# State recurrence of a gated SSM layer: the square sum computed as a polynomial in the reciprocal norm

## What was changed

State w is no longer kept for each step. What is kept is X(t) = w(t) M, the bare d(t), and |d(t)|^2, which ScalarE now forms for a whole chunk. As w(t+1) = r(t) X(t) + d(t+1), the next square sum is q(t+1) = r(t)^2 |X(t)|^2/64 + r(t) 2 X(t).d(t+1)/64 + |d(t+1)|^2/64 + eps. VectorE computes |X|^2, X.d, 1/q(t) (which is r(t)^2) and `known`, the sum of the first and the last term; GpSimd adds the middle term in an instruction of its own and takes the power. w itself is made later, 128 tokens at a time (`token_states`), from X, d and r, which three DMAs for each quarter of a chunk bring to the token layout instead of one. The layer norm's powers of the next chunk ride in the second column of the power of a step instead of standing alone.

```diff
-            def square_sum(i, t):
-                wait_for(dve, "w_ready", CT, i, t + 1)
-                w_eps = dw[0:B, t, CE:CD + S]
-                V.scalar_tensor_tensor(out=wq[:], in0=w_eps, scalar=1.0 / S, in1=w_eps, op0=ALU.mult, op1=ALU.mult,
-                                       accum_out=q[:]).then_inc(s["q_ready"], 1)
+            def inner_products(i, t):
+                X, d = x_at(t), (t + 1) % CT
+                at = slice((t + 1) % 2, (t + 1) % 2 + 1)
+                wait_for(dve, "q_ready", CT, i, t + 1)
+                V.reciprocal(rr[:], q).then_inc(s["rr_ready"], 1)
+                V.scalar_tensor_tensor(out=products[:, 0, :], in0=X, scalar=1.0 / S, in1=X, op0=ALU.mult, op1=ALU.mult,
+                                       accum_out=xx[:, at])
+                V.scalar_tensor_tensor(out=products[:, 1, :], in0=X, scalar=2.0 / S, in1=dw[0:B, d, CD:CM2],
+                                       op0=ALU.mult, op1=ALU.mult, accum_out=xd[:, at]).then_inc(s["xd_ready"], 1)
+                wait_for(dve, "xd_ready", CT, i, t + 2)
+                wait_for(dve, "rr_ready", CT, i, t + 2)
+                V.scalar_tensor_tensor(out=known[:, at], in0=xx[:, at], scalar=rr[:], in1=dw[0:B, d, CC:CD],
+                                       op0=ALU.mult, op1=ALU.add).then_inc(s["known_ready"], 1)

             def even_step(i, t):
...
-                V.scalar_tensor_tensor(out=dw[0:B, t, CD:CM], in0=dw[0:B, before, CM:CM2], scalar=r,
-                                       in1=dw[0:B, t, CD:CM], op0=ALU.mult, op1=ALU.add).then_inc(s["w_ready"], 1)
-                square_sum(i, t)
                 wait_for(dve, "p_ready", PAIRS, i, t // 2 + 1)
-                V.scalar_tensor_tensor(out=dw[0:B, t, CM:SLOT], in0=scanP[0:B, 0:2 * S], scalar=r,
-                                       in1=dw[0:B, t, CM:SLOT], op0=ALU.mult, op1=ALU.add
-                                       ).then_inc(s["rest_ready"], 1)
+                V.scalar_tensor_tensor(out=dw[0:B, t, CM2:SLOT], in0=scanP[0:B, 0:2 * S], scalar=r_at(t - 1),
+                                       in1=dw[0:B, t, CM2:SLOT], op0=ALU.mult, op1=ALU.add).then_inc(s["x_ready"], 1)
+                next_d(i, t + 1)
+                wait_for(dve, "x_ready", CT, i, t + 1)
+                inner_products(i, t)

-            def odd_step(i, t):
...
-                V.scalar_tensor_tensor(out=dw[0:B, t, CD:CM], in0=dw[0:B, before, CM:CM2], scalar=r,
-                                       in1=dw[0:B, t, CD:CM], op0=ALU.mult, op1=ALU.add).then_inc(s["w_ready"], 1)
-                square_sum(i, t)
-                V.transpose(wT[0:32, 0:S], dw[:, t, CD:CM]).then_inc(s["wT_ready"], 1)
...
-                V.scalar_tensor_tensor(out=dw[0:B, t, CM:CM2], in0=dw[0:B, before, CM2:SLOT], scalar=r,
-                                       in1=dw[0:B, t, CM:CM2], op0=ALU.mult, op1=ALU.add).then_inc(s["a_ready"], 1)
+            def odd_first(i, t):
...
+                V.scalar_tensor_tensor(out=x_at(t), in0=dw[0:B, t - 1, CM2:CM], scalar=r_at(t - 1),
+                                       in1=dw[0:B, t, CM:SLOT], op0=ALU.mult, op1=ALU.add).then_inc(s["x_ready"], 1)
+
+            def odd_second(i, t):
+                wait_for(dve, "x_ready", CT, i, t + 1)
+                V.transpose(wT[0:32, 0:S], x_at(t, 32)).then_inc(s["wT_ready"], 1)
+                inner_products(i, t)
...
                 for t in range(CT):
-                    if F:
-                        (odd_step if t % 2 else even_step)(i, t)
+                    scan = F and (i < LAST or t < CT - 1)
+                    if scan and t % 2:
+                        odd_first(i, t)
...          (the heavy work's piece of step t, as before)
+                    if C and t == V_TOKENS_LATE:
+                        token_states(i - 1, NQ - 1)
+                    if F and t in tokens_at:
+                        token_states(i, tokens_at.index(t))
+                    if scan:
+                        (odd_second if t % 2 else even_step)(i, t)
...
+            def token_states(c, q):
+                wait_for(dve, W_IN[q], 48, c, 48)
+                V.scalar_tensor_tensor(out=wtok[:, q, S + CD:TR0], in0=wtok[:, q, 0:S], scalar=wtok[:, q, TR0:TR0 + 1],
+                                       in1=wtok[:, q, S + CD:TR0], op0=ALU.mult, op1=ALU.add
+                                       ).then_inc(s["token_done"], 1)
...
-            def step(i, t):
+            def step(i, t, parts):
+                wait_for(pool, "known_ready", CT, i, t + 1)
+                wait_for(pool, "r_ready", CT, i, t)
+                nc.gpsimd.tensor_scalar(q, r_at(t - 1 if t else -1), xd[:, t % 2:t % 2 + 1], known[:, t % 2:t % 2 + 1],
+                                        ALU.mult, ALU.add).then_inc(s["q_ready"], 1)
...
                 wait_for(pool, "q_ready", CT, i, t + 1)
-                nc.gpsimd.tensor_tensor(dw[0:B, t, CR:CR + 1], q[:], minus_half[0:B, 0:1],
-                                        ALU.pow).then_inc(s["r_ready"], 1)
...
+                elif rides and "S" in parts:
...
+                    ins = nc.gpsimd.tensor_tensor(scalars[:, r:b + 1:b - r], scalars[:, 0:a + 1:a],
+                                                  minus_half[:, 0:2], ALU.pow)
+                else:
+                    ins = nc.gpsimd.tensor_tensor(r_at(t), q, minus_half[0:B, 0:1], ALU.pow)
+                ins.then_inc(s["r_ready"], 1)
```

More of the change, by code:

```diff
@@ L34 @@
 PAIRS = CT // 2
-CR, CE, CD, CM, CM2, SLOT = 0, 1, 2, 2 + S, 2 + 2 * S, 2 + 3 * S
+CC, CD, CM2, CM, SLOT = 0, 1, 1 + S, 1 + 2 * S, 1 + 3 * S
+TR0, TR, TOKEN = 1 + 2 * S, 2 + 2 * S, 3 + 2 * S
+RR = 1
+LN0 = RR + CT + 1
 OUT = [f"out{j}" for j in range(NJ)]
@@ L71 @@
 V_CONV = (3, 4, 5, 6, 7, 8, 9, 10, 11, 12, 13, 14, 17, 18, 19, 20)
+V_TOKENS = (31, 45, 59)
+V_TOKENS_LATE = 4
 V_YS = (15, 16)
@@ L76 @@
 V_G = (49, 50, 53, 54, 57, 58, 61, 62)
-POOL_LN = range(34, 46)
+POOL_LN = (34, 35, 40, 45)
+POOL_LN_Z = range(36, 40)
+POOL_LN_X = range(41, 45)
 PE_Z_FIRST = (8, 9, 10, 11)
@@ L83 @@
 LAST = NC - 1
-PE_W_LAST = (42, 43, 53)
+PE_W_LAST = (42, 43, 54)
+V_TOKENS_LAST = (31, 39, 53)
 PE_SSM_LAST = (48, 50, 57)
@@ L155, in build @@
         unused = sb("unused", [P, H])
-        ln = sb("ln", [P, 9, NJ])
+        scalars = sb("scalars", [P, LN0 + 9 * NJ])
+        ln = scalars[:, LN0:].rearrange("p (a j) -> p a j", a=9)
+        q = scalars[0:B, 0:1]
         z = sb("z", [P, NJ, H])
@@ L165, in build @@
         dT = sb("dT", [P, TOK])
-        dtok = sb("dtok", [P, NQ, 3 * S])
-        dw = sb("dw", [32, CT, SLOT])
-        wtok = sb("wtok", [P, NQ, CD + S])
+        dtok = sb("dtok", [P, NQ, SLOT])
+        ring = sb("ring", [32, S + CT * SLOT])
+        dw = ring[:, S:].rearrange("p (t e) -> p t e", e=SLOT)
+        wtok = sb("wtok", [P, NQ, TOKEN])
         wr = sb("wr", [P, NQ, P])
@@ L180, in build @@
         wT = sb("wT", [P, 32 + WIDE])
-        wq = sb("wq", [B, S + 1])
-        q = sb("q", [B, 1])
+        products = sb("products", [B, 2, S])
+        xx = sb("xx", [B, 2])
+        xd = sb("xd", [B, 2])
+        known = sb("known", [B, 2])
+        rr = sb("rr", [B, 1])
         banks = [ctx.enter_context(nc.psum_tensor(f"bank{n}", [P, TOK], F32)) for n in range(8)]
@@ L248, in wait_ln @@
             if n >= 0:
-                if n < 3:
-                    k = {LN_Z: (HALO_LN, SETUP_LN_Z, SETUP_LN_Z)[n], LN_OPS: (HALO_LN, SETUP_LN, SETUP_LN)[n]}.get(k, k)
+                k = {"z": (HALO_LN, SETUP_LN_Z, SETUP_LN_Z, LN_Z), "all": (HALO_LN, SETUP_LN, SETUP_LN, LN_OPS)
+                     }[k][min(n, 3)] if k in ("z", "all") else k
                 wait_for(eng, "ln_done", 1, (0, HALO_LN, HALO_LN + SETUP_LN)[n] if n < 3
@@ L291, in build, with x_at, r_at @@
         last_o = [banks[1 + q % 2] for q in range(NQ)]
+        def x_at(t, rows=B):
+            return ring[0:rows, 0:S] if t in (-1, CT - 1) else dw[0:rows, t, CM:SLOT]
+        def r_at(t):
+            return scalars[0:B, RR + t + 1:RR + t + 2]
         block = ctx.enter_context(nc.Block())
@@ L338, in send_w @@
                 wait_for(sp, "wr_done", NQ, c, 0)
-                sp.dma_start(wtok[:, q, :],
-                             dw[0:B, QT * q:QT * q + QT, 0:CD + S]).then_inc(s[W_IN[q]], 16)
+                rows = ring[0:B, SLOT * QT * q:SLOT * QT * (q + 1)].rearrange("p (t e) -> p t e", e=SLOT)
+                sp.dma_start(wtok[:, q, 0:TR0], rows[:, :, 0:TR0]).then_inc(s[W_IN[q]], 16)
+                for col, lag in ((TR0, 0), (TR, 1)):
+                    first = RR + QT * q + lag
+                    sp.dma_start(wtok[:, q, col:col + 1],
+                                 scalars[0:B, first:first + QT].unsqueeze(2)).then_inc(s[W_IN[q]], 16)
             def prefetch_xa(c):
@@ L374, in _ @@
             prefetch_xa(1)
-            for q in range(NQ - 1):
+            for q in range(NQ // 2):
                 send_d(0, q)
@@ L383, in iteration @@
                 if "F" in parts:
-                    send_d(i, NQ - 1)
```

(82 more changed lines are left out.)

71 lines of the change are left out of this document (28 added, 43 removed).

## The program it belongs to

```python
xn = layernorm(x)                                   # x: 8 x 2048 x 512, fp32
x_norm = layernorm(xn, ln_in_g, ln_in_b); x_norm += conv1d(x_norm)   # 3 taps per channel
gate, input_gate = split(x_norm @ gate_w.T + gate_b)                  # 512 -> 2 x 512
Bm = x_norm * sigmoid(input_gate) @ B_w.T + B_b                       # 512 -> 64
Cm = x_norm @ C_w.T + C_b
A_bar = expm(dt_A * A)                                                # 64 x 64
def step(state, bc):                                                  # 2048 steps, one after the other
    s = layernorm(state @ A_bar + b_t, ln_st_g, ln_st_b)              # 8 rows of 64
    return s, c_t * s
ssm = ys @ D_w.T + D_b
g = silu(xn @ W.T + b + low_rank(xn))
out = x + ssm * sigmoid(gate) * g
```

## Where the time went without the edit

| what | before |
|---|---|
| time, median of 3 runs | 2490.5 us (2489.75 to 2491.14) |
| span of the profiled execution | 2485.8 us |
| PE busy | 2447.1 us (98%) |
| DVE busy | 2188.3 us (88%), 10934 instructions |
| POOL busy | 1240.0 us (50%), 2433 instructions |
| ACT busy | 1013.3 us (41%) |
| chain that ended last | POOL 42%, DVE 30%, PE 15%, issue 12% |
| PE clock granted | 0.9 or more of full speed in all slices but the last |

### Profiler output for the unedited kernel

One profiled execution on the slowest core, in us unless ns is written; L12 is line 12 of the kernel. 1 busy time (PEld: TensorE's weight loads), 2 busy tenths in 40 slices (PEclk: granted clock), 3 DMA queues, 4 the chain that ended last, 5 costly groups with the idle time before them and its releaser, 6 DMA issues.

```text
span 2485.8 us, 42423 instructions
## 1 busy us (share of the span) xinstructions
PE 2447.1 (98%) x10031; PEld 1310.3 (53%) x10031; DVE 2188.3 (88%) x10934; ACT 1013.3 (41%) x1859; POOL 1240.0 (50%) x2433
## 2 busy tenths in 40 slices
PE   8999999999999999999999999999999999999996
PEld 4555555555555555555555555555555555555544
DVE  6798889988889988889988889988899888899887
ACT  5444343444434444433443434443334444334310
POOL 2544555544555545555545555445555455555443
PEclk9999999999999999999999999999999999999998
DMA  3112211212211212212122112122112122121121
GB/s 113 24 50 53 60 43 41 53 49 56 60 38 45 52 48 60 52 37 54 48 52 60 43 41 55 47 56 60 43 40 52 49 58 57 35 50 49 34 60 36
DMA packets 99678, 125.14 MB, mean 50 GB/s; under 512 B 31975, under 2 KB 48743, under 8 KB 99432
## 3 DMA queue, kind: packets, MB, share of 16 engines
q1 hardware_dynamic: 98560, 121.12, 20.0%
q10 hardware_dynamic: 872, 1.31, 0.2%
HBM read 71.96 MB, written 33.55 MB: 42 GB/s over the span
## 4 chain that ended last, share of the span: by engine, by line
POOL 42%; DVE 30%; PE 15%; issue 12%; ACT 0%; DMA 0%; POOLq 0%; SPq 0%; DVEq 0%; ACTq 0%
POOL dw L429 38%; DVE wq L946 13%; DVE dw L973 8%; DVE dw L959 8%; POOL ln L456 4%; PE bank L1260 3%; PE bank L1249 3%; PE bank L1239 2%; PE bank L1327 2%; PE bank L1328 1%; PE bank L1270 1%; PE bank L1279 1%; PE bank L1288 0%; PE bank L1190 0%; PE bank L1213 0%
## 5 line engine op out<-in xcount | busy, mean ns | idle before, releaser
L429 POOL TENSOR_TENSOR dw<-q,minus_half 8x1 f32<-8x1 f32 x2048 | 1085.7, 530 | 1186.9 <-DVE wq L946 1153.7
L1327 PEld LDWEIGHTS bank<-Mscan,wT 128*65 128x65 f32 x2046 | 228.2, 136 | 617.5 <-issue 606.2
L1249 PE MATMUL bank<-xnorm,gateT 128*128 128x512 f32 x1024 | 507.8, 595 | 0.9 <-DVE sgT L899 0.9
L946 DVE SCALAR_TENSOR_TENSOR wq<-dw 8x65 f32<-8x65 f32 x2048 | 443.6, 217 | 70.2
L1260 PE MATMUL bank<-xnorm,gateT 128*128 128x512 f32 x1024 | 500.5, 595 | 0.1
L1239 PE MATMUL bank<-xnT,WT 128*128 128x512 f32 x1024 | 494.7, 593 | 0.0
L1327 PE MATMUL bank<-Mscan,wT 128*65 128x128 f32 x2046 | 404.2, 279 | 15.0 <-DVE wT L976 12.2
L1328 PE MATMUL bank<-Mscan,wT 128*65 128x128 f32 x2046 | 391.8, 273 | 0.0
L973 DVE SCALAR_TENSOR_TENSOR dw<-dw 8x64 f32<-8x64 f32 x1024 | 279.4, 273 | 110.8 <-POOL dw L429 85.9
L963 DVE SCALAR_TENSOR_TENSOR dw<-bank,dw 8x128 f32<-8x128 f32 x1024 | 343.1, 335 | 9.6 <-PE bank L1328 7.4
L959 DVE SCALAR_TENSOR_TENSOR dw<-dw 8x64 f32<-8x64 f32 x1024 | 279.6, 273 | 77.0 <-POOL dw L429 75.4
(11 more groups left out here) (188 smaller groups left out, 2740.9 us busy)
## 6 DMA issues: line engine op xcount, KB each, us to landing
xc<-in_x SPq DMA_DIRECT2D x252, 128.0 KB, 2.8
xa<-in_x SPq DMA_DIRECT2D x252, 128.0 KB, 2.7
out<-o SPq DMA_DIRECT2D x248, 128.0 KB, 2.4
dw<-dtok SPq DMA_DIRECT2D x127, 96.0 KB
wtok<-dw SPq DMA_DIRECT2D x128, 33.0 KB
gateT<-in_gateT SPq DMA_DIRECT2D x1, 2048.0 KB
WT<-in_WT SPq DMA_DIRECT2D x1, 1024.0 KB, 7.8
xa<-in_x SPq DMA_DIRECT2D x4, 256.0 KB
```

The lines of the kernel that those rows point to most:

```text
L429: nc.gpsimd.tensor_tensor(dw[0:B, t, CR:CR + 1], q[:], minus_half[0:B, 0:1], ALU.pow).then_inc(s["r_ready"], 1)
L946: V.scalar_tensor_tensor(out=wq[:], in0=w_eps, scalar=1.0 / S, in1=w_eps, op0=ALU.mult, op1=ALU.mult, accum_out=q[:]).then_inc(s["q_ready" ...
L1249: ins = mm(mbank["gate", m][:], gateT[:, k, P * m:P * m + P], xnorm[p][:, k, :], start=(k == 0), stop=(k == KH - 1))
L1327: mm(scanP[0:WIDE, 0:2 * S], wT[:, 0:WIDE], Mscan[:, 0, :], start=True, stop=False)
```

## Measured

New time over old: 1.115, so slower.

| | before | after |
|---|---|---|
| time, median of 3 runs | 2490.5 us (2489.75 to 2491.14) | 2776.9 us (2775.83 to 2777.02) |
| ratio | | 1.115 (95% interval 1.113 to 1.117) |
| span of the profiled execution | 2485.8 us | 2775.2 us |
| from step to step, mean of the middle chunks | 1.177 us | 1.318 us |
| DVE busy, instructions | 2188.3 us (88%), 10934 | 2549.3 us (92%), 17206 |

The kernel is 286 us slower, by far more than the 165 us forecast. A chunk takes 84.3 us instead of 75.3 us (measured by the starts of the powers in both traces), and 32 chunks with 9.0 us more each are nearly the whole difference: setup and tail grew by about 1 us each.

A forecast was written before the change was run, and what follows sets the result against it. VectorE was taken to become the bound: 61 + 17.5 + 1.5 = 80 us a chunk against 75.1, plus 0.5 for the look-ahead; about 5.3 us more in each of 32 chunks, 170 us, gives 2655 us, range 2570 to 2735.

The forecast's parts named there:

- The side (slower): Whole kernel: slower than before, chance 0.89, against faster 0.09 and within 0.2% 0.02.
- The recurrence's own instructions: VectorE, each step: X, reciprocal, \|X\|^2, X.d with its wait and `known` need 0.96 us; odd steps the same.
- the strongest way to a faster kernel: VectorE: small dependent instructions cost some 0.15 us less a step, queue fits under 1.17 us, near 2430 us; faster 0.09.
- The look-ahead: TensorE, steps without a heavy piece: too little time between transpose and use, 0.5 us added for a chunk.
- The heavy pieces, the token pieces and the odd steps without a piece: VectorE, each chunk: 50 heavy pieces of about 0.35 us add 17.5 us, the other two 1.5 us.
- 64 steps of 0.96 us: VectorE, each chunk: the recurrence's instructions over 64 steps, counted as 61 us.
- `known`: VectorE, each step: the instruction for `known` costs 0.07 us.
- X with its wait in even steps: VectorE, even steps: X costs 0.33 us plus 0.03 us wait, 0.36 us.
- the products: VectorE: an accumulating product such as \|X\|^2 costs 0.16 us from start to start.
- the wait for X.d's sum: VectorE, each step: X.d with the wait for its sum costs 0.30 us, as from square sum to power before.
- the reciprocal of odd steps: VectorE: a reciprocal costs 0.07 us, estimated as half of a one-element instruction's 0.14 us; odd steps need the same sum.
- riding powers do not matter: GpSimd: with VectorE as the bound, neither the riding powers nor GpSimd's shorter share matter.

## Afterwards

### Why the kernel became slower, and why the range missed it

**Main cause.** The kernel went from 2490.5 to 2776.9 us because VectorE's in-order queue ran out of room. Before, GpSimd's power of 0.53 us stood in each step's loop, a step took 1.17 us, and VectorE's own work of about 1.05 us (even) or 1.11 us (odd) with a heavy piece, 0.06 us more with one of the convolution's, was done in its shadow. The change takes the power out of the loop but puts a reciprocal, a second product, the wait for that product and `known` into the queue of every step, and of the four short updates of state in two steps it removes only two. In the trace after, two steps with heavy pieces take 2.61 us from start to start, against 2.35 us, and VectorE has 65% of the chain where GpSimd had 42%. What shows the cause rather than argues it: one more product in each step cost the changed kernel 230 us (3006.8), and the same kind of product cost even the kernel before 101 us (2591.7); without the product X.d the changed kernel took 2662.9 us; without GpSimd's new instruction it still took 2751.1 us.

Two steps, an even and an odd one, make a pair, and the queue alone holds only one half of it: from the even X (the X of the even step) to the odd step's transpose, about 1.50 us. The heavy pieces are the neighbouring chunks' work between the steps. From the transpose to the next even X, TensorE's look-ahead (the product of X with M and M squared for the next two steps, which the even X needs) sets the time: 1.12 us pass with a heavy piece between and 1.14 us without, and in 95% of the pairs X starts within 0.135 us of the look-ahead's end. With a heavy piece the queue is only 0.04 us below it, so the larger part of the loss is the queue's; with half of the look-ahead left out the kernel still took 2743.4 us.

**What was right.** The side (slower), the engine that runs out of room, and the method: the forecast priced VectorE's instructions by the distance between starts and not by duration. The recurrence's own instructions were put at 0.96 us a step, heavy piece aside; two steps take 1.00 + 0.92 = 1.92 us in the trace, which is the sum forecast. The claim that the strongest way to a faster kernel was a queue that fits under 1.17 us was fair, but by the trace each step would have had to be 0.14 us shorter (9.0 us / 64) even to draw level.

**Which step failed.** The forecast had 80.5 us for a chunk of 64 steps, and 84.3 us were measured; 32 times the 3.8 us between are the miss. These terms carry it.

1. The look-ahead: "Steps without a heavy piece leave the look-ahead too little time; I add 0.5 us for a chunk." This was the large error. In 7 of 32 pairs nothing heavy stands between the transpose and the even step's X. There transpose to X takes 1.14 us, against the 0.76 us of the forecast's prices: 7 x 0.38 = 2.7 us, 2.2 us more than was added. Most of it is the distance from `known` to X, 0.42 instead of 0.07 us, of which 0.28 us are a wait for the look-ahead; another 0.08 us are the reciprocal's wait for GpSimd's q. With half of the look-ahead taken out the distance from `known` to X fell to 0.21 us, and the kernel to 2743.4 us.
2. The heavy pieces, the token pieces and the odd steps without a piece were put at 17.5 + 1.5 = 19.0 us for a chunk. Measured are 19.5 us for the pieces and 0.4 us for the odd steps, 0.9 us more in all. The 25 heavy pieces ahead of a transpose take 0.353 us in the mean, as forecast, but those ahead of an even X take 0.395 us, and 0.352 us when the look-ahead came sooner or another product gave it time. So here too part of a "queue" term was the look-ahead beside it.
3. 64 steps of 0.96 us are 61.4 us; the sum took 61, and 0.4 us for a chunk were dropped.

The last 0.3 us are what remains of errors that cancelled. `known` was priced at half of a one-element instruction, 0.07 us; it takes 0.14 to 0.15 us from start to start (duration 0.207 us), 4.3 us a chunk more than forecast in the 57 steps outside the first term. X with its wait in even steps took 0.38 instead of 0.36 us and the reciprocal behind it 0.08 instead of 0.07 us. Against these the products cost 0.13 instead of 0.16 us, the wait for X.d's sum 0.25 instead of 0.30 us, and the reciprocal of odd steps 0.04 instead of 0.07 us. That the sum of the step came out right was partly luck.

The forecast named one bound and added a small allowance for the next. The traces show three bounds close to one another: the queue, the loop from transpose over look-ahead to the even X, and GpSimd's serial pair of q and power (1.13 us a step, 1.30 us where a second power rides along). Taking 0.26 us for two steps out of the queue alone, by leaving out X.d, brought 114 us, as half of it went back into waits for the look-ahead; a shorter look-ahead alone brought 33 us, and both at once 201 us, to 2576.0 us. There GpSimd's pair holds the 8 steps of 64 with a riding power, about 40 us of the 85 that still separate this kernel from the one before. The forecast's sentence that riding powers do not matter holds for the changed kernel as it is, and would not for a shorter queue.

The Trainium skill, in "VectorE: DVE Perf Modes", section on the TRN2 errata, says that a fixed cost is paid by every instruction, so that many small tiles pay it each time. The trace agrees: `known` on 8x1 elements lasts 0.207 us, the product on 8x64 lasts 0.208 us. The same skill's "Vector Engine (DVE) Microarchitecture Reference", section "Measured stream behaviour on trn2", has 1.04 ns for a column and about 75 ns for each instruction after overlap, 0.14 us for 64 columns as an estimate. The products' 0.13 us agree, but `known` with one column takes 0.14 us from start to start where that estimate has 0.076 us, and there the measurement decides.

What stays open: ScalarE's squares and the two small DMAs for each quarter were not tried apart; ScalarE, the DMAs and SyncE's queue have 0% of the chain of waits. The remainder above the kernel before when both X.d and half of the look-ahead are left out (2576.0 us) is explained only in part. The products, the riding powers and the later making of w were changed together with the reordering of the step, and no kernel with one of these parts alone in the kernel before was run, other than the added product.

### What to carry to other kernels

Taking the longest instruction out of a serial loop gains nothing if the engine that does the rest has no room: first sum that engine's queue by the distances between starts, with all waits between dependent instructions, for each kind of step, and compare it with the period. Here about 0.1 us of room a step was all there was, and trading one GpSimd wait for three small VectorE instructions cost 11.5%. When two loops are within a few per cent of one another, price both for each kind of step: a cut in one alone brings at most the distance to the next, and the steps with the least filling work, not the average ones, tell which is next.

### What the runs showed of the hardware

A scalar_tensor_tensor on VectorE costs nearly the same on 8x1 as on 8x64: 0.207 us (`known`) and 0.208 us (X.d) long, and 0.137 us (`known`) and 0.131 us (|X|^2) from start to start. A reciprocal on 8x1 costs 0.04 to 0.08 us from start to start, so with a single element the kind of instruction decides the cost. From a product to an instruction that waits for its accumulated sum 0.25 us pass, and VectorE shows only some 0.04 us of that as idle. On GpSimd a multiply-and-add on 8x1 takes 0.34 us and 0.08 us later the power that reads its result starts; behind a power 0.18 us pass until the next q, so such a pair takes 1.13 us. A power on 128x2 takes 0.70 us where one on 8x1 takes 0.53 us and one on 128x1 also 0.53 us. So a second power riding along adds 0.17 us to the step's pair instead of 0.53 us behind it, which is no gain where the 0.53 us lay in the shadow. From the transpose on VectorE to the instruction that uses the look-ahead's result 1.12 us pass: 0.37 us to the first matmul, 0.62 us for its four fp32 matmuls of 128 columns, 0.13 us to VectorE.
